# Cross-attention and a gated linear-attention block on 8 cores: x loaded ahead of most of ctx, own-tile copies ahead of the ctx scale, gates moved back

## The chip, the cores and the metric

One Trainium2 chip, all 8 of its cores, each with its own copy of the program and its own 64 of the 512 tokens of each of the 4 positions. The metric is the device time of the slowest core in microseconds, median of the runs. A measurement of this kernel can tell about 2% from no change.

## The reference, cut to what matters

`x` is (4, 512, 512), `ctx` is (4, 512, 512); both are quantised to fp8 with one scale over the whole tensor, so each core has to see all of `x` and all of `ctx` before it can scale its own part.

```
xn    = layernorm(x)
x_dq  = fp8(xn  * 448 / max|xn|)  / scale          # one maximum over the whole of xn
w_dq  = fp8(ctx * 448 / max|ctx|) / scale          # one maximum over the whole of ctx
x     = x + einsum('bmk,bkn->bmn', x_dq, w_dq) + mask
h     = layernorm(x)                               # the block below runs over the 4 positions
h     = silu(h[l-1] * conv_w[:, 0] + h[l] * conv_w[:, 1])
q, k, v, g = silu(h @ Wq), h @ Wk, h @ Wv, h @ Wg  # 16 heads, rotary on q and k
route = argmax(softmax(v . router_w))              # 2 ways; scores weigh q, one-hot selects k
o     = (causal q.k of the same route / count) @ v # per head, 4 positions
o     = (o - mean) / sqrt(var + 1e-5)              # per head
out   = x + (silu(g) * o) @ Wout
```

## The kernel before

Everything is written engine by engine, by hand, in one pass; each engine runs its list in order, and semaphores order the lists against each other. A wait at the head of a list holds all that stands behind it. There are no loops over tiles beyond those below.

**Loads.** SyncE issues all loads in one queue, in the order of `LOADS`: `x` comes in chunks (`x0`, `x1` of two 128x512 tiles, `x2` to `x4` of four), `ctx` in halves of a position (`c0`, `c1` one half, `c2` to `c4` two halves each). Then the centring matrix, the turned v weights, taps, rotary factors and the q/k, gate and output weights.

**Statistics of x (8 chunks of 2 tiles).** ScalarE squares each tile around its mean, with the sum accumulated. The mean comes from one of three places: VectorE's `moments` for chunk 0, GpSimd's `tree` for the chunks in `TREES` (GpSimd adds twice, VectorE's `end_tree` sums the last 128 columns, L397), or an extra ScalarE pass for the others (L227). VectorE takes the largest square of each chunk (`x_max`, L372) and of each ctx half (`ctx_max`, L378). A chain VectorE, TensorE (a matmul that spreads the maximum over the partitions, L725), VectorE, GpSimd (a power, L673) makes the rows' scale `rs` (`s_vpe` at L428 tells that VectorE has done its part). ScalarE makes `val` and `mag` of the two own tiles (L245, L247); VectorE rounds them in `round_up` and `round_down` (L432, L437).

**Scale of ctx.** After the eighth `ctx_max` and a reduction, TensorE spreads the maximum (L743) and VectorE makes `sc` (L446 to L448), which raises `s_sc`. Then ScalarE makes `ctx_z` for each position (`ctx_z_round`, L257) and VectorE `ctx_a` and `ctx_c` (L453, L458). TensorE transposes the own rounded tiles (`turn_own`, L738), ScalarE copies them out in one or two steps (`take_own`, L253), and `attend` multiplies (L759): positions 0 and 1, then 2 and 3.

**v weights.** `centre_wv(0..7)` on TensorE folds the per-head centring and the router into the v weights (L773); `take_wv` on ScalarE copies them out of PSUM. `centre_wv(u)` for u >= 4 waits for `take_wv(u - 4)`.

**Block.** Per 128-row tile (two positions): `add_x1`, `normalise` (L483), `turn_x1` (transposes, L782), `tap_here` (L269), `convolve` (L496), `silu_y` (L277); per position `project_qk`, `project_v`, `project_g` (all L789), `take_qk`, `take_v`, `take_g`, the rotary `turn`, `dot`, `pick`, `share_of`, `weigh` (o of one position), `square_o`, `head_squares`, `gate`, `norm` (z), `turn_z` (L834), `take_zT`, and the output: `project_rows` for positions 0 and 1 (L845), `project_halves(2)` and `(3)` (L858). GpSimd's `choices(0)`, `choices(1)` compare routes and count them; a power (L711, 128x16) gives the inverse roots of the head variances of positions 0 and 1. ScalarE loads its function table anew ahead of the first silu (L320) and of the square root (L344).

**Fillers.** `keep_warm(n)` (L731) and `fill(n)` (L823) are n matmuls of 128 columns whose results nobody reads, on TensorE between real ones; `keep_warm` writes to the bank `ps_spare`.

Of the kernel before, what the change touches and what calls it, by code (L numbers as in the profile page):

```python
# [10 lines left out]
def xattn_ffn_kernel(nc: bass.Bass, x, ctx, mask, w_qk, w_v_turned, w_g, w_o, w_taps, w_routes, c_ident, c_centre,  # L11
# [24 lines left out]
    MOMENTS, TREES = (0,), (3, 5, 6, 7)  # L36
    TREE_END = 128
    SQUARE_ORDER = (0, 1, 2, 3, 4, 5, 6, 7)
    LOADS = ("x0", "c0", "x1", "c1", "x2", "c2", "x3", "x4", "small", "c3", "c4")
# [3 lines left out]
    with ExitStack() as es:  # L43
# [75 lines left out]
        ps_spare = bank[3]  # L119
# [83 lines left out]
        def _(act):  # L203
# [105 lines left out]

            act.wait_ge(s_sc, 1)  # L310
            ctx_z_round(0)
            take_own(0, ((0, 1.0),), s_xqe)
            ctx_z_round(1)
            take_own(0, ((1, 2.0), (2, -2.0)), s_xqs)
            ctx_z_round(2)
            ctx_z_round(3)
            take_own(1, ((0, 1.0),), s_xqe)
            for u in range(4):
                take_wv(u)
# [8 lines left out]
            take_qk(1)  # L328
            take_v(1)
            tap_here(1)  # L330
            take_g(0)
            take_g(1)
            silu_y(2)
            silu_y(3)
            square_o(0, 2)
            take_qk(2)
            take_v(2)
            take_v(3)
            take_qk(3)
            take_g(2)  # L340
            take_g(3)
            take_zT(0)
            take_zT(1)
            nc.scalar.activation(root_warm[:, :], half[:, :], ACT.Sqrt)  # L344
            square_o(2, 1)
            root_heads(2)
            square_o(3, 1)
            take_zT(2)
            root_heads(3)
# [3 lines left out]
        def _(dve):  # L353
# [50 lines left out]
            ctx_max(2)  # L404
            ctx_max(3)
            end_tree(0)
            x_max(2)
            x_max(3)
            end_tree(1)
            x_max(4)  # L410
            end_tree(2)
            x_max(5)
            ctx_max(4)
            end_tree(3)
            x_max(6)
            dve.wait_ge(s_sq, CHUNKS)
# [7 lines left out]
            ctx_max(5)  # L424
# [15 lines left out]

            ctx_max(6)
            link(ctx_max(7))
            nc.vector.tensor_reduce(cmax1[:, :], cmax[:, :], AX, ALU.max).then_inc(s_cmax, 1)
            round_up(0)
# [5 lines left out]
            round_down(0)  # L450
# [165 lines left out]
            add_x1(1)  # L616
            turn(1)
            normalise(1)
            dot(0, 2)
            convolve(1)  # L620
# [4 lines left out]
            weigh(1)  # L625
            head_squares(0, 2)
            turn(2)
            gate(0, 2)
            dot(2, 1)
            norm(0, 2)  # L630
# [4 lines left out]
            weigh(2)  # L635
            weigh(3)
            head_squares(2, 1)
            gate(2, 1)
            invert_root(2)
            norm(2, 1)  # L640
            head_squares(3, 1)
            gate(3, 1)
# [7 lines left out]
        def _(pool):  # L650
# [52 lines left out]
            for t in range(OWN):  # L703
                pool.wait_ge(s_var2, t + 1)
                nc.gpsimd.tensor_tensor(ln2[:, t, 1:2], ln2[:, t, 0:1], mhalf[:, 0:1], ALU.pow).then_inc(s_rstd2, 1)  # L705
                if t:
                    choices(0)
# [7 lines left out]
        def _(pe):  # L715
# [17 lines left out]
            def turn_own(t):  # L733
# [3 lines left out]
                for k in range(K):  # L737
# [6 lines left out]
                             start=True, stop=True).then_inc(s_gc, 1)  # L744
            keep_warm(12)
            turn_own(0)
            keep_warm(26)

            def attend(ls, parts):

# [205 lines left out]
```

## Time and profile before

| what | us |
|---|---|
| median of 3 runs (97.8 to 98.88) | 97.86 |
| the profiled execution | 98.47 |
| its longest span (core 7) | 96.7 |
| spans of cores 0 to 3 | 95.2, 94.7, 94.8, 94.1 |
| spans of cores 4 to 7 | 95.8, 95.6, 95.9, 96.7 |
| mean granted clock of cores 0 to 3 | 1.000 each |
| of cores 4 to 7 | 0.991, 0.991, 0.991, 0.974 |
| TensorE busy on core 7 | 56.0 |
| VectorE | 64.3 |
| ScalarE | 50.2 |
| GpSimd | 20.1 |

A span runs from the first to the last instruction of a core; the time of the execution is longer than the longest span by what lies around it. In the rows below, times are from the start of the core's span, lines are those of the kernel before, and the part in brackets is how long the engine stood before the instruction and what released it.

### The profile page before, as it was taken

The page shows a single profiled execution, that of the slowest core. Times are in us where ns is not written, and L with a number is a line of the kernel's source. Part 1 is how long each engine was busy: PE and PEld are TensorE (multiplying, and loading weights), DVE is VectorE, ACT ScalarE, POOL GpSimd, SP SyncE. Part 2 cuts the span into 40 slices and gives each one's busy share as a digit, 9 for nine tenths or more (in the row PEclk, how much of TensorE's full clock was granted, in tenths as well). Part 3 has the DMA queues.
Part 4 walks back from the last instruction along what each step waited for, and adds up shares of the span by engine and source line. Part 5 has one row for each costly group of instructions (what it writes and reads, how often), then busy time and mean ns, then how long its engine had stood idle before and what let it go on. Part 6 is the DMA issues. An engine that isn't in the chain of part 4 may idle for free.

```text
span 96.7 us, 1319 instructions; the slowest of 8 cores (94.1 to 96.7 us)
## 1 busy us (share of the span) xinstructions
PE 56.0 (58%) x450; PEld 35.1 (36%) x450; DVE 64.3 (67%) x128; ACT 50.2 (52%) x123; POOL 20.1 (21%) x35
## 2 busy tenths in 40 slices
PE   0000000003910049962997999997969999798980
PEld 0000000001200049861456954663636665335440
DVE  1253655196499699799926999729865949994601
ACT  6041296609995901999989971224461331852000
POOL 0000006208393196100002000114007571000000
PEclk9999999999999999999759999999999998899999
DMA  3969999999999869995000000130000000000031
GB/s 56 249 85 263 403 385 312 319 346 328 345 359 284 284 117 326 322 359 234 7 3 0 0 0 0 30 85 0 0 0 0 7 0 0 0 0 0 19 143 54
DMA packets 3495, 13.84 MB, mean 143 GB/s; under 512 B 801, under 2 KB 1441, under 8 KB 2209
## 3 DMA queue, kind: packets, MB, share of 16 engines
q1 hardware_dynamic: 3490, 13.77, 45.5%
q8 instruction: 3, 0.05, 0.2%
q14 instruction: 2, 0.02, 0.1%
HBM read 12.98 MB, written 0.52 MB: 140 GB/s over the span
## 4 chain that ended last, share of the span: by engine, by line
PE 42%; ACT 20%; DMA 16%; DVE 12%; issue 3%; SPq 3%; POOL 1%; ACTq 0%; POOLq 0%; DVEq 0%
PE bank L789 21%; DMA craw<-in_ctx 16%; PE bank L759 7%; ACT squares L233 5%; DVE cmax L378 5%; PE bank L845 4%; PE bank L858 4%; ACT ctx_z L257 4%; DVE xmax L372 2%; PE bank L773 2%; SPq L167 2%; ACT val L245 2%; ACT mag L247 1%; PE bank L834 1%; ACT squares L227 1%
## 5 line engine op out<-in xcount | busy, mean ns | idle before, releaser
L719 PE MATMUL bank<-mask_row,ones 1*64 1x512 f32 x8 | 3.7, 1066 | 23.4 <-DMA mask_row<-in_mask 23.4
L378 DVE TENSOR_REDUCE cmax<-craw 128x1 f32<-128x1024 f32 x8 | 9.5, 1213 | 7.6 <-DMA craw<-in_ctx 7.6
L233 ACT ACTIVATE squares<-X,nmean 128x512 f32<-128x512 f32 x16 | 11.3, 714 | 4.1 <-DVE nmean L390 3.9
L372 DVE TENSOR_REDUCE xmax<-squares 128x2 f32<-128x1024 f32 x8 | 9.7, 1214 | 2.8 <-ACT squares L233 2.8
L719 PEld LDWEIGHTS bank<-mask_row,ones 1*64 1x64 f32 x8 | 0.9, 212 | 24.5 <-issue 24.5
L664 POOL TENSOR_TENSOR tree<-X 128x512 f32<-128x512 f32 x4 | 5.1, 1268 | 21.1 <-DMA X<-in_x 21.1
L789 PE MATMUL bank<-Wqk,y 128*64 128x256 f32 x64 | 7.7, 382 | 0.9 <-ACT y L277 0.8
L257 ACT ACTIVATE ctx_z<-craw,sc 128x2048 fp8e4<-128x2048 f32 x4 | 7.9, 2000 | 0.0
L789 PE MATMUL bank<-Wv,y 128*64 128x264 f32 x64 | 7.6, 386 | 0.0
L789 PE MATMUL bank<-Wg,y 128*64 128x256 f32 x64 | 7.6, 391 | 0.0
L731 PE MATMUL bank<-ident 128*128 128x128 bf16 x74 | 6.5, 265 | 0.0
L731 PEld LDWEIGHTS bank<-ident 128*128 128x128 bf16 x74 | 6.2, 124 | 0.1
L227 ACT ACTIVATE squares<-X 128x512 f32<-128x512 f32 x6 | 3.7, 619 | 4.7 <-DMA X<-in_x 4.7
L705 POOL TENSOR_TENSOR ln<-ln,mhalf 128x1 f32<-128x1 f32 x2 | 1.1, 546 | 22.8 <-DVE ln L479 22.8
L789 PEld LDWEIGHTS bank<-Wqk,y 128*64 128x64 f32 x64 | 4.4, 137 | 3.6 <-ACT y L277 1.5
L789 PEld LDWEIGHTS bank<-Wg,y 128*64 128x64 f32 x64 | 4.6, 139 | 2.4 <-issue 0.2
L789 PEld LDWEIGHTS bank<-Wv,y 128*64 128x64 f32 x64 | 4.5, 137 | 2.6
L725 PE MATMUL bank<-ident,rmax 128*128 128x128 f32 x2 | 0.8, 488 | 8.1 <-DVE rmax L423 8.1
L453 DVE TENSOR_SCALAR ctx_a<-craw,sc 128x2048 fp8e4<-128x2048 f32 x4 | 5.1, 1281 | 0.0
L458 DVE TENSOR_SCALAR ctx_c<-ctx_a 128x2048 fp8e4<-128x2048 fp8e4 x4 | 4.9, 1227 | 0.1
L287 ACT ACTIVATE route<-bank 128x8 f32<-128x8 f32 x4 | 0.7, 178 | 7.8 <-PE bank L789 7.8
L858 PE MATMUL bank<-Wo,X 128*64 128x256 f32 x32 | 3.9, 385 | 0.7 <-ACT X L308 0.7
(121 smaller groups left out, 122.2 us busy)
## 6 DMA issues: line engine op xcount, KB each, us to landing
X<-in_x SPq DMA_DIRECT2D x3, 1024.0 KB, 15.9
craw<-in_ctx SPq DMA_DIRECT2D x3, 1024.0 KB, 19.0
X<-in_x SPq DMA_DIRECT2D x2, 512.0 KB, 6.7
craw<-in_ctx SPq DMA_DIRECT2D x2, 512.0 KB, 9.2
Wvt<-in_w_v_turned SPq DMA_DIRECT2D x1, 1024.0 KB, 24.1
Wqk<-in_w_qk SPq DMA_DIRECT2D x1, 1024.0 KB, 22.2
Wg<-in_w_g SPq DMA_DIRECT2D x1, 1024.0 KB, 24.7
Wo<-in_w_o SPq DMA_DIRECT2D x1, 1024.0 KB, 24.8
```

Of the source, the lines that this page charges most:

```text
L227: ins = nc.scalar.activation(squares[:, n % 3, i % PARTS, :], X[:, i, :], ACT.Identity, accum_out=rsum[:, i:i + 1])
L233: ins = nc.scalar.activation(squares[:, n % 3, i % PARTS, :], X[:, i, :], ACT.Square, bias=nmean[:, i:i + 1], accum_out=None if c in MOMEN ...
L257: nc.scalar.activation(ctx_z[:, l, :], craw[:, l, :], ACT.Identity, scale=sc[:, 0:1], saturate=True).then_inc(s_ctx_z, 1)
L372: nc.vector.tensor_reduce(xmax[:, c * PARTS:(c + 1) * PARTS], squares[:, n % 3, :, :], AX, ALU.max).then_inc(s_xmax, 1)
L378: return nc.vector.tensor_reduce(cmax[:, h:h + 1], craw[:, h // 2, h % 2 * width:(h % 2 + 1) * width], AX, ALU.max, apply_absolute_value=True)
L453: nc.vector.tensor_scalar(ctx_a[:, l, :], craw[:, l, :], sc[:, 0:1], 0.5, ALU.mult, ALU.mult, saturate=False).then_inc(s_ctx_a, 1)
L458: nc.vector.tensor_scalar(ctx_c[:, l, :], ctx_a[:, l, :], HW_MAX / 2, -HW_MAX / 2, ALU.min, ALU.max, saturate=False).then_inc(s_ctx_c, 1)
L664: link(nc.gpsimd.tensor_tensor(here[:, :, :], X[:, at, 0:D // 2], X[:, at, D // 2:], ALU.add))
L731: nc.tensor.matmul(ps_spare[:, 0:P], ident16[:, :], ident16[:, :], start=True, stop=True)
L759: ins = nc.tensor.matmul(ps_x[t][rows(l % 2), :], xqT[:, i, t, at], part_[:, l, k * D:(k + 1) * D], start=of == "z" and k == 0, stop=of == ...
L789: ins = nc.tensor.matmul(ps[rows(h), 0:width], y[:, l // 2, k, rows(l % 2)], w[:, k, h * width:(h + 1) * width], start=k == 0, stop=k == K ...
L858: ins = nc.tensor.matmul(ps_out[l][rows(c), 0:HALF], zT[:, l, j * P + h * TOK:j * P + (h + 1) * TOK], Wo[:, b, c * HALF:(c + 1) * HALF], s ...
```

## The change

It changes only orders, and which chunks have trees:

- Loads: `c2` goes from behind `x2` to behind the small constants, so `x3`, `x4` and the constants come one place earlier. Chunk 4 of x gets its mean from a tree on GpSimd, no longer from a ScalarE pass.
- VectorE, front: `ctx_max(2)` and `(3)` leave their place ahead of the first `end_tree` and stand ahead of the variance and behind the x maximum; `ctx_max(4)` and `(5)` come after the rows' scale; `round_up(0)` and `round_down(0)` come ahead of `ctx_max(7)` and of the ctx scale.
- ScalarE: the copies of own tile 0 stand ahead of the wait for the ctx scale; `take_wv(0..3)` ahead of `ctx_z_round(3)`.
- TensorE, front: 16 warming matmuls and `turn_own(0)` ahead of the ctx maximum instead of 36 ahead and 12 behind it; 24 instead of 26 afterwards; the spare bank is another. `centre_wv(0..3)` ahead of the first attention, `centre_wv(4..7)` ahead of `turn_x1(0)`.
- Block: tile 1 is normalised, transposed and convolved earlier; the gate of position 1 goes behind q and k of position 3, the gate of position 3 behind the transposes of z of positions 0 and 1; `fill(16)` is gone. On VectorE `gate(0, 2)` and `norm(0, 2)` go behind `weigh(2)`; on GpSimd `choices(1)` goes ahead of the power. ScalarE's order follows.

```diff
--- before.py
+++ after.py
@@ -33,10 +33,10 @@
     UP = 2.0 ** 20
     LEAST_MAGIC = 1.5 * 2.0 ** -6 * UP
 
-    MOMENTS, TREES = (0,), (3, 5, 6, 7)
+    MOMENTS, TREES = (0,), (3, 4, 5, 6, 7)
     TREE_END = 128
     SQUARE_ORDER = (0, 1, 2, 3, 4, 5, 6, 7)
-    LOADS = ("x0", "c0", "x1", "c1", "x2", "c2", "x3", "x4", "small", "c3", "c4")
+    LOADS = ("x0", "c0", "x1", "c1", "x2", "x3", "x4", "small", "c2", "c3", "c4")
     X_LOADS = ((0,), (1,), (2, 3), (4, 5), (6, 7))
     CTX_LOADS = ((0,), (1,), (2, 3), (4, 5), (6, 7))
 
@@ -116,7 +116,7 @@
         ps_mask = bank[4], bank[5]
         ps_xq = bank[4], bank[5]
         ps_wv = bank[2], bank[3], bank[6], bank[7]
-        ps_spare = bank[3]
+        ps_spare = bank[5]
         ps_t = bank[4], bank[5]
         ps_qk = bank[0], bank[6], bank[2], bank[6]
         ps_v = bank[3], bank[7], bank[3], bank[7]
@@ -307,16 +307,16 @@
                 act.wait_ge(s_zT, l + 1)
                 nc.scalar.activation(zT[:, l, :], ps_zT[l][:, 0:HALF], ACT.Copy).then_inc(s_zTe, 1)
 
+            take_own(0, ((0, 1.0),), s_xqe)
+            take_own(0, ((1, 2.0), (2, -2.0)), s_xqs)
             act.wait_ge(s_sc, 1)
             ctx_z_round(0)
-            take_own(0, ((0, 1.0),), s_xqe)
             ctx_z_round(1)
-            take_own(0, ((1, 2.0), (2, -2.0)), s_xqs)
             ctx_z_round(2)
+            for u in range(4):
+                take_wv(u)
             ctx_z_round(3)
             take_own(1, ((0, 1.0),), s_xqe)
-            for u in range(4):
-                take_wv(u)
             nc.scalar.activation(silu_warm[:, :], mhalf[:, 0:1], ACT.Silu)
             tap_here(0)
             silu_y(0)
@@ -326,27 +326,27 @@
             take_qk(0)
             take_v(0)
             take_qk(1)
+            tap_here(1)
             take_v(1)
-            tap_here(1)
-            take_g(0)
-            take_g(1)
             silu_y(2)
             silu_y(3)
-            square_o(0, 2)
+            take_g(0)
             take_qk(2)
             take_v(2)
+            square_o(0, 2)
             take_v(3)
             take_qk(3)
+            take_g(1)
+            square_o(2, 1)
             take_g(2)
-            take_g(3)
             take_zT(0)
             take_zT(1)
+            take_g(3)
             nc.scalar.activation(root_warm[:, :], half[:, :], ACT.Sqrt)
-            square_o(2, 1)
+            square_o(3, 1)
             root_heads(2)
-            square_o(3, 1)
+            root_heads(3)
             take_zT(2)
-            root_heads(3)
             take_zT(3)
 
         @block.vector
@@ -401,18 +401,17 @@
             x_max(0)
             ctx_max(1)
             x_max(1)
-            ctx_max(2)
-            ctx_max(3)
             end_tree(0)
             x_max(2)
+            end_tree(1)
             x_max(3)
-            end_tree(1)
+            end_tree(2)
             x_max(4)
-            end_tree(2)
+            end_tree(3)
             x_max(5)
-            ctx_max(4)
-            end_tree(3)
+            end_tree(4)
             x_max(6)
+            ctx_max(2)
             dve.wait_ge(s_sq, CHUNKS)
             nc.vector.tensor_scalar(vpe[:, :], ssq[:, :], 1.0 / D, LN_EPS, ALU.mult, ALU.add).then_inc(s_ssq, 1)
             x_max(7)
@@ -421,7 +420,7 @@
             dve.wait_ge(s_xmax, CHUNKS)
             link(nc.vector.tensor_tensor(ratio[:, :], ratio[:, :], xmax[:, :], ALU.mult))
             nc.vector.tensor_reduce(rmax[:, :], ratio[:, :], AX, ALU.max).then_inc(s_rmax, 1)
-            ctx_max(5)
+            ctx_max(3)
             dve.wait_ge(s_gx, 1)
             link(nc.vector.tensor_reduce(gx[:, :], ps_amax_x[:, 0:P], AX, ALU.max))
             link(nc.vector.tensor_scalar(sx[:, 0:1], gx[:, :], FP8_EPS ** 2, None, ALU.max))
@@ -438,16 +437,18 @@
                                                in1=val[:, t, :], op0=ALU.max, op1=ALU.subtract,
                                                reverse1=True).then_inc(s_xq, 1)
 
+            ctx_max(4)
+            ctx_max(5)
             ctx_max(6)
+            round_up(0)
+            round_down(0)
             link(ctx_max(7))
             nc.vector.tensor_reduce(cmax1[:, :], cmax[:, :], AX, ALU.max).then_inc(s_cmax, 1)
-            round_up(0)
             dve.wait_ge(s_gc, 1)
             link(nc.vector.tensor_reduce(gc[:, :], ps_amax_c[:, 0:P], AX, ALU.max))
             link(nc.vector.tensor_scalar(sc[:, 2:3], gc[:, :], FP8_EPS, 1.0 / FP8_MAX, ALU.max, ALU.mult))
             link(nc.vector.reciprocal(sc[:, 0:1], sc[:, 2:3]))
             dve.sem_inc(s_sc, 1)
-            round_down(0)
 
             def ctx_a_round(l):
                 nc.vector.tensor_scalar(ctx_a[:, l, :], craw[:, l, :], sc[:, 0:1], 0.5, ALU.mult, ALU.mult,
@@ -614,32 +615,32 @@
             ctx_c_round(3)
             turn(0)
             add_x1(1)
+            normalise(1)
             turn(1)
-            normalise(1)
+            convolve(1)
             dot(0, 2)
-            convolve(1)
             pick(0)
             pick(1)
             share_of(0)
             weigh(0)
             weigh(1)
+            turn(2)
+            dot(2, 1)
             head_squares(0, 2)
-            turn(2)
-            gate(0, 2)
-            dot(2, 1)
-            norm(0, 2)
             dot(3, 1)
             pick(2)
             pick(3)
             share_of(1)
             weigh(2)
+            gate(0, 2)
+            norm(0, 2)
             weigh(3)
             head_squares(2, 1)
             gate(2, 1)
+            head_squares(3, 1)
+            gate(3, 1)
             invert_root(2)
             norm(2, 1)
-            head_squares(3, 1)
-            gate(3, 1)
             invert_root(3)
             norm(3, 1)
             add_rows()
@@ -705,11 +706,11 @@
                 nc.gpsimd.tensor_tensor(ln2[:, t, 1:2], ln2[:, t, 0:1], mhalf[:, 0:1], ALU.pow).then_inc(s_rstd2, 1)
                 if t:
                     choices(0)
+            choices(1)
             pool.wait_ge(s_hvar, 1)
             two = slice(0, 2)
             link(nc.gpsimd.tensor_scalar(hvar[:, two, :], hvar[:, two, :], 1.0 / HDV, LN_EPS, ALU.mult, ALU.add))
             nc.gpsimd.tensor_tensor(hrstd[:, two, :], hvar[:, two, :], mhalf[:, :].rearrange("p (l h) -> p l h", l=2), ALU.pow).then_inc(s_hrstd, 1)
-            choices(1)
 
         @block.tensor
         def _(pe):
@@ -738,13 +739,13 @@
                     ins = nc.tensor.transpose(dst[:, k * P:(k + 1) * P], xq[:, t, k * P:(k + 1) * P], ident16[:, :])
                 ins.then_inc(s_xqT, 1)
 
-            keep_warm(36)
+            pe.wait_ge(s_mask, 2)
+            turn_own(0)
+            keep_warm(16)
             pe.wait_ge(s_cmax, 1)
             nc.tensor.matmul(ps_amax_c[:, 0:P], cmax1[:, :].broadcast_to([P, P]), ident[:, :],
                              start=True, stop=True).then_inc(s_gc, 1)
-            keep_warm(12)
-            turn_own(0)
-            keep_warm(26)
+            keep_warm(24)
 
             def attend(ls, parts):
 
@@ -767,6 +768,8 @@
                 pe.wait_ge(s_wvt, 16)
                 if u >= 4:
                     pe.wait_ge(s_wve, u - 3)
+                if u == 2:
+                    pe.wait_ge(s_vpe, 1)
                 if u == 3:
                     pe.wait_ge(s_sc, 1)
                 for j in range(2):
@@ -859,33 +862,32 @@
                                                Wo[:, b, c * HALF:(c + 1) * HALF], start=b == 0, stop=b == K - 1)
                 ins.then_inc(s_E, 1)
 
+            for u in range(4):
+                centre_wv(u)
             attend((0, 1), "zac")
             turn_own(1)
-            for u in range(4):
+            for u in range(4, 8):
                 centre_wv(u)
             turn_x1(0)
-            for u in range(4, 8):
-                centre_wv(u)
             project_qk(0)
             attend((2, 3), "z")
             attend((2, 3), "a")
             attend((2, 3), "c")
             project_v(0)
             project_qk(1)
+            turn_x1(1)
             project_v(1)
-            turn_x1(1)
             project_g(0)
-            project_g(1)
             project_qk(2)
             project_v(2)
             project_v(3)
             project_qk(3)
+            project_g(1)
             project_g(2)
-            project_g(3)
             turn_z(0)
             turn_z(1)
+            project_g(3)
             project_rows()
-            fill(16)
             turn_z(2)
             fill(4)
             project_halves(2)
```

## Rows read from the trace of the kernel before

**Rows 1.** The spans of the cores, with the mean granted clock

```profile
core 0: 95.2 us, clock 1.000
```

**Rows 2.** VectorE of core 0: start, us, line, tiles, count, idle before

```profile
19.14 2.35 DVE L378 TENSOR_REDUCE cmax<-craw 128x1 f32<-128x1024 f32 x2 [3.40 <-DMA craw<-in_ctx]
...
32.95 0.17 DVE L417 TENSOR_SCALAR vpe<-ssq 128x16 f32<-128x16 f32 x1 [0.78 <-ACT squares L233]
...
36.72 0.23 DVE L428 TENSOR_SCALAR vpe<-vpe,sx 128x2 f32<-128x2 f32 x1
36.86 2.34 DVE L378 TENSOR_REDUCE cmax<-craw 128x1 f32<-128x1024 f32 x2
...
40.58 0.29 DVE L446 TENSOR_REDUCE gc<-bank 128x1 f32<-128x128 f32 x1
```

**Rows 3.** The chain that ended last, core 0: start, us, what

```profile
41.35 1.99 ACT ctx_z L257
...
53.59 1.04 ACT conv L269 x4
...
55.12 1.95 PE bank L789 x16
```

**Rows 4.** TensorE of core 0, from 70 us on

```profile
70.67 1.95 PE L789 MATMUL bank<-Wqk,y 128*64 128x256 f32 x16 [0.79 <-ACT y L277]
...
82.52 3.65 PE L845 MATMUL bank<-Wo,X 128*64 128x512 f32 x16 [0.58 <-issue]
86.11 1.07 PE L823 MATMUL bank<-ident 128*128 128x128 bf16 x16
...
90.66 1.95 PE L858 MATMUL bank<-Wo,X 128*64 128x256 f32 x16 [0.47 <-ACT X L308]
```

**Rows 5.** GpSimd of core 0, the trees

```profile
22.21 1.27 POOL L664 TENSOR_TENSOR tree<-X 128x512 f32<-128x512 f32 x1 [4.55 <-DMA X<-in_x]
...
25.26 1.27 POOL L664 TENSOR_TENSOR tree<-X 128x512 f32<-128x512 f32 x1 [0.98 <-DMA X<-in_x]
...
27.29 1.26 POOL L664 TENSOR_TENSOR tree<-X 128x512 f32<-128x512 f32 x1
```

**Rows 6.** TensorE of core 0, 35 to 49 us

```profile
35.88 3.33 PE L731 MATMUL bank<-ident 128*128 128x128 bf16 x36
...
39.77 0.83 PE L731 MATMUL bank<-ident 128*128 128x128 bf16 x12
...
45.77 1.05 PE L759 MATMUL bank<-ctx_z,xqT 128*64 128x512 fp8e4 x8 [1.78 <-ACT ctx_z L257]
...
48.68 0.40 PE L738 MATMUL bank<-ident,xq 128*128 128x128 bf16 x4
```

**Rows 7.** TensorE of core 2

```profile
39.84 1.42 PE L731 MATMUL bank<-ident 128*128 128x128 bf16 x12
```

**Rows 8.** ScalarE of core 0, q of position 3

```profile
77.95 0.28 ACT L282 ACTIVATE craw<-bank 128x128 f32<-128x128 f32 x1 [1.17 <-PE bank L789]
```

**Rows 9.** VectorE of core 0, from 76 us on

```profile
76.36 0.69 DVE L585 TENSOR_TENSOR X<-X,hrstd 128x512 f32<-128x512 f32 x1
...
82.58 0.18 DVE L547 TENSOR_TENSOR coef<-coef,weight 128x32 f32<-128x32 f32 x1
```

**Rows 10.** GpSimd of core 0, the power of the first two variances

```profile
72.54 2.93 POOL L711 TENSOR_TENSOR hrstd<-hvar,mhalf 128x16 f32<-128x16 f32 x1
```

**Rows 11.** Core 7 by stretch: TensorE, VectorE, ScalarE, GpSimd, clock, DMA

```profile
46.75:50.25 3.50, 3.50 (x18) 1.67 (x19) 1.66 (x5) 3.50 (x2) 0.00 (x0) 0.52 0.03 7
...
80.75:85.25 4.50, 3.97 (x24) 1.91 (x22) 4.26 (x11) 2.83 (x7) 0.00 (x0) 0.82 0.00 0
```

**Rows 12.** TensorE of core 7

```profile
45.65 1.05 PE L759 MATMUL bank<-ctx_z,xqT 128*64 128x512 fp8e4 x8 [1.78 <-ACT ctx_z L257]
...
50.12 0.48 PE L738 MATMUL bank<-ident,xq 128*128 128x128 bf16 x4
```

**Rows 13.** TensorE of core 4

```profile
82.81 3.97 PE L845 MATMUL bank<-Wo,X 128*64 128x512 f32 x16 [0.54 <-issue]
```

## The prediction

> **What bounds the kernel now.** I read the spans of the cores first. Core 0 ran at a granted clock of 1.000 and spans 95.2 us [rows 1]; by the table above core 6 spans 95.9 and core 7, the slowest, 96.7. The profiled execution took 98.47 us, 1.77 more than its longest span, and lies 0.6 above the median of 97.86. So I argue on core 0, whose clock never fell, and put the others' losses on top.
>
> Next the order of time on each engine. VectorE stands until `ctx` chunk 2 has landed, then spends 2.35 us on it, and only after that closes the tree that ScalarE's next squares wait for [rows 2]: the x statistics are queued behind a ctx load. They end at 32.95, their scale at 36.96 [rows 2]. VectorE then does the last two ctx maxima, and the ctx scale lets ScalarE start `ctx_z` at 41.35 [rows 2, 3]. From there to the first tap at 53.59 ScalarE never stops: 12.24 us [rows 3]. Later TensorE is the path: it stood 0.79 us before the third q and k at 70.67, and after that runs to the end with short waits [rows 4].
>
> **The x chain: earlier by 2.85 us.** With `x3` and `x4` in the places of `c2` and `x3`, `x3` lands near 19.1, where `c2` lands now, and `x4` near 22.2, where `x3` lands now [rows 2, 5]. GpSimd makes a tree in 2.03 us [rows 5]. Trees of chunks 4 to 7 then end at 21.2, 23.2, 25.25 and 27.3 (the third could start at once, its data being there), each followed by a 0.35 us sum and 1.8 us of squares, so the last squares end near 29.5. VectorE has moved `ctx_max(2)` in front of the variance, which starts at 30.1. From variance to the rows' scale is 4.0 us with one ctx maximum inside, as now [rows 2]: 34.1, against 36.96. ScalarE's `val` and `mag` follow 1.46 us later and are ready at 37.1.
>
> **The ctx scale: later by 1.2 us.** This is where the gain goes. VectorE now has chunks 4, 5 and 6 at 1.17 each [rows 2] (37.5), `round_up(0)` and `round_down(0)` (38.8), then chunk 7 and the reduction: 40.1; now the two chunks end at 39.2 and the reduction 0.2 later. The matmul that spreads this maximum stands on TensorE behind `turn_own(0)`, which waits for 38.8, and 16 warming matmuls. Their price has two ends: 12 of them took 0.83 us on core 0 and 1.42 on core 2, whose engine had not yet reached full rate [rows 6, 7]; 16 are 1.1 or 1.9. Before they start TensorE has been idle since the x maximum at 33, about 5 us. After its idle time before 35.3 it needed 3.33 us for 36 on core 0 [rows 6], where full rate would be 2.5. I take the slow end: 38.85 + 0.45 (four transposes) + 1.75 = 41.05, 0.75 for the matmul, 0.75 for the chain to ScalarE (now 40.58 to 41.35 [rows 2, 3]): `ctx_z` starts at 42.55, 1.2 later than now. The quick end is 41.5.
>
> **ScalarE after it: shorter by 1.45 us.** The three copies of `take_own(0)` (0.48 + 0.97) now come ahead of the scale, in time in which ScalarE waits for it. The four `take_wv` and the table load only change places. 12.24 - 1.45 = 10.79 to the first tap, and 1.53 more to q and k of position 0: 42.55 + 12.3 = 54.9, now 55.1. Front gain 0.2 us. The first four `centre_wv` move ahead of the attention: 1.9 us in a time in which TensorE waits for `ctx_z(1)`. They wait for GpSimd's product and the turned weights, both there by then; if they were late the attention would be too, one for one.
>
> **From position 0 to the third q and k: earlier by 3.4.** VectorE's own chain (0.65 shorter after the scale, `round_down(0)` being ahead of it) gives the last `ctx_c` at 58.5, TensorE arrives there at 58.4. The attention ends at 59.35; `project_v(0)` and `project_qk(1)` take it to 62.9, and `xn` of the second tile is ready at 62.7, because `normalise(1)` now precedes `turn(1)`, which used to hold it behind q and k of position 1. Then the transposes, `project_v(1)` and one `project_g`: q and k of position 2 start at 67.1, taps and silu (66.5) having been done under them, against 70.67 [rows 4]. Of the 3.5, 1.8 is `project_g(1)` moved behind, the rest are the two waits. q and k of position 3 end 7.28 us after those of position 2 start [rows 4, 8]: 74.4, now 77.95.
>
> **From there to the end: 2.7 of it given back.** VectorE's chain from q and k of position 3 to the end of `weigh(2)` is 77.95 to 82.58 [rows 8, 9], 4.63. Now `gate(0, 2)` (0.6) and `norm(0, 2)` (0.7 [rows 9]) stand behind that, so the first two z are ready at 80.35. GpSimd's power (2.93 [rows 10]) behind `choices(1)` ends at 78.7, hidden by 0.9; if `choices(1)` came a microsecond late it would show. TensorE has `project_g(1)` and `project_g(2)`, 3.5 us, and stands from 77.9 to 80.35: a hole of 2.4 us that was not there. Transposes (0.65) and `project_g(3)` (1.8) follow, and `project_rows` starts at 82.8, where it now starts at 82.52 [rows 4]. From there to the last halves it is 8.14 us now [rows 4], less 0.9 for the sixteen filling matmuls, which are gone (1.07 with their end, in the same rows): 90.05, now 90.66. ScalarE's late table load keeps z of position 2 until 86.3, just before TensorE wants it. Net gain 0.6 us. The cores of the second die now end at 95.6 to 96.7; the undisturbed ones among them, at 95.6 to 95.9, less 0.6, and with part of their slower stretch gone, the longest undisturbed span is about 94.9, or 96.7 us with the 1.77.
>
> **The new holes and the clock.** The change makes TensorE wait at two places. One is before q and k of position 0: `centre_wv` 4 to 7 now end at 51.65, where they used to fill the wait for the silu; until 54.9 there are only four transposes, 2.6 us idle. The other is the 2.4 us at 78. What such a hole does is seen on core 7: after 1.78 us idle the granted clock went to half (1.2 GHz) for 3.4 us, mean 0.52 over the stretch [rows 11], and the attention took 4.47 us to the next transpose against 2.91 on core 0, which had the same 1.78 us and kept 2.4 GHz [rows 6, 12]. So 1.78 us idle cost one core of eight 1.56 us, and after 5 to 9 us idle all cores started slow. The two new holes lie between; with transposes in them they span 3.2 and 3.1 us, and the time is that of the slowest of eight cores. I take it that each drops the clock on some cores, and at both places on at least one core. Both stretches that follow (q and k, attention; gate, output rows) are TensorE's and have no slack, so the price is paid in full, 1.3 to 1.75 each, 1.4 in the middle.
>
> **Rivals.**
> *Both falls (my forecast), 42%.* 96.7 + 2.8 = 99.5, own range 98.9 to 100.4.
> *One fall only, 17%.* Core 7 is one of eight at 1.78 us, for it. 98.1.
> *No fall, 14%: the other side.* One mechanism: the 2.4 us hole at 78 and the one at 52 stay below what drops the clock, as 1.78 us did on seven cores. Then only the moved gates count. It decides for a gain once the holes cost less than the 0.6 to 1.1 us won: 96.7.
> *The scale is not late, 12%.* TensorE is up to full rate, or `round_up(0)` comes sooner: `ctx_z` at 41.5, everything 1.05 earlier, no fall: 95.6.
> *A longer slow stretch, 15%.* On core 7 of the second die the clock averaged 0.82 over 4.5 us after a run of projections without a gap [rows 11], and `project_rows` took 3.97 against 3.65 [rows 4, 13]. The change takes away the waits at 65 and 70, so that TensorE runs unbroken from 54.9 to 77.9. If this began 9 us earlier it would cost 9 x 0.23 = 2.1 us on top of one fall or more; a fall that lasts twice 3.4 us, since the hole reaches into it, costs as much. 101.5. The Trainium skill ("TensorE: Matmul & The Clock Gate", section "Seeing it yourself") states such a limit for a die on which three cores run dense matmuls, 13/16 of the clock; 13/16 is 0.81, and the trace's 0.82 agrees with it.
>
> **Numbers.** A measurement of this kernel tells about 2% (2 us) from no change. Forecast 99.5, +1.7%. Low 96.5 takes in the undisturbed case and leaves out the early scale; high 101.5 takes in half of the longest. Above 99.8 lie 0.4 of the first case and the last: 0.32. Below 95.9 lies the early scale: 0.12. The rest, 0.56, is within 2%.
>
> **What would show it.** In the profile after: rows' scale near 34.1; the ctx scale and `ctx_z` near 42.5 with TensorE's matmul the releaser; q and k of position 0 near 54.9, of position 2 at 67 to 69; TensorE waiting some 2.4 us for z of `norm(0, 2)`; granted clock at 0.5 for some 3.4 us after each hole on several cores. If the ctx scale is at or before 41.4, or no core's clock falls after the holes, I am wrong in those steps and the time is under 97.

## The result and the profile after

The change takes 100.91 us (median of 4, 100.19 to 102.1) against 98.37 us of the kernel before, ratio 1.0246, interval [1.0181, 1.0311]. The whole interval lies above 1, so the change is slower; its lower end lies under 1.02, so it is not sure that it is slower by the 2% that this measurement can tell. A ratio is taken over the faster executions of both kernels, without those in which one die ran longer at a lower clock, and so is not the quotient of the medians. Beside the experiments below, on another chip, it gave 1.0212 [1.0152, 1.0271]. The forecast was 99.5 us, 1.7% above the 97.86 us of the kernel before.

The profiled execution took 100.19 us. First its cores: the span and the mean granted clock of TensorE. No core is at 1.000 any more, and the longest span is core 3's, which has the lowest clock.

```profile
core 0: 95.3 us, clock 0.985
...
core 3: 98.4 us, clock 0.951
...
core 7: 97.5 us, clock 0.953
```

The clock by stretch on core 3 (columns as in [rows 11]). The first and the last row are falls to half the clock (1.2 GHz), right behind the two new holes; the middle one is a stretch at 0.81, which all eight cores of this execution had.

```profile
54.75:58.25 3.50, 3.50 (x22) 1.71 (x18) 3.43 (x7) 1.93 (x7) 0.00 (x0) 0.51 0.00 0
68.50:76.00 7.50, 7.50 (x60) 4.62 (x56) 5.00 (x13) 2.08 (x9) 1.03 (x5) 0.82 0.00 0
...
82.00:85.50 3.50, 3.12 (x14) 1.95 (x16) 3.40 (x7) 0.77 (x2) 0.00 (x0) 0.52 0.02 5
```

TensorE of core 3, which answers to [rows 4, 6, 12]. A hole is a stretch in which TensorE stands idle. The holes are the 1.76 us ahead of q and k of position 0 (with 0.98 ahead of the four transposes before it) and the 2.75 us ahead of the transposes of z. The 16 matmuls behind the first take 2.84 us instead of the 1.95 of core 0 below, the 16 of the last gate 2.96 instead of 1.95.

```profile
53.90 2.84 PE L792 MATMUL bank<-Wqk,y 128*64 128x256 f32 x16 [1.76 <-ACT y L277]
...
82.39 1.11 PE L837 MATMUL bank<-ident,X 128*128 128x128 f32 x4 [2.75 <-DVE X L586]
83.43 2.96 PE L792 MATMUL bank<-Wg,y 128*64 128x256 f32 x16
...
93.83 1.95 PE L861 MATMUL bank<-Wo,X 128*64 128x256 f32 x16 [0.47 <-ACT X L308]
```

The same engine on core 0, which had no fall. It has the same two holes, 0.98 and 1.74, and 2.72. Its last output halves start at 90.72, where they started at 90.66 in [rows 4]. Even here nothing is left of what the change wins: the output rows start at 83.12, 0.6 us later than in [rows 4].

```profile
38.17 1.91 PE L732 MATMUL bank<-ident 128*128 128x128 bf16 x16
39.87 0.74 PE L746 MATMUL bank<-ident,cmax 128*128 128x128 f32 x2
...
51.35 0.66 PE L785 MATMUL bank<-ident,xn 128*128 128x128 f32 x4 [0.98 <-DVE xn L484]
53.74 1.95 PE L792 MATMUL bank<-Wqk,y 128*64 128x256 f32 x16 [1.74 <-ACT y L277]
...
66.06 2.06 PE L792 MATMUL bank<-Wqk,y 128*64 128x256 f32 x16
...
74.37 3.67 PE L792 MATMUL bank<-Wg,y 128*64 128x256 f32 x32
80.75 0.66 PE L837 MATMUL bank<-ident,X 128*128 128x128 f32 x4 [2.72 <-DVE X L586]
81.34 1.95 PE L792 MATMUL bank<-Wg,y 128*64 128x256 f32 x16
83.12 3.60 PE L848 MATMUL bank<-Wo,X 128*64 128x512 f32 x16
87.02 0.44 PE L837 MATMUL bank<-ident,X 128*128 128x128 f32 x2 [0.30 <-DVE X L586]
...
90.72 1.95 PE L861 MATMUL bank<-Wo,X 128*64 128x256 f32 x16 [0.47 <-ACT X L308]
```

The front of core 0, VectorE and then ScalarE, which answer to [rows 2, 3]. The rows' scale is done at 32.83, 4.1 us earlier than before. The ctx maximum is reduced at 38.86, but VectorE then stands 1.79 us for the matmul that spreads it, and `ctx_z` starts at 41.41, where it was 41.35.

```profile
29.10 0.16 DVE L416 TENSOR_SCALAR vpe<-ssq 128x16 f32<-128x16 f32 x1
...
32.60 0.23 DVE L427 TENSOR_SCALAR vpe<-vpe,sx 128x2 f32<-128x2 f32 x1
...
38.70 0.16 DVE L446 TENSOR_REDUCE cmax<-cmax 128x1 f32<-128x8 f32 x1
40.65 0.29 DVE L448 TENSOR_REDUCE gc<-bank 128x1 f32<-128x128 f32 x1 [1.79 <-PE bank L746]
```

```profile
41.41 5.79 ACT L257 ACTIVATE ctx_z<-craw,sc 128x2048 fp8e4<-128x2048 f32 x3 [1.43 <-DVEq L451]
```

The end of the chain that ended last, on core 0 (start, us, what). The way from the last gate to the transposes of z of position 2 goes over ScalarE's copy of that gate, its table load and a square, not over TensorE's output rows.

```profile
83.33 0.38 ACT craw L296
...
83.73 1.28 ACT L345
...
85.23 0.32 ACT X L300
...
86.54 0.44 DVE X L586
...
87.02 0.45 PE bank L837 x2
```

### The profile page after: what moved, and what is told of

Read it like the earlier page. It is cut to its first block and busy times, and to the rows that moved or that the text cites. A ratio compares the mean times of both kernels' runs of the same rounds, so it can differ in the third digit from the quotient of the medians.

```text
span 98.4 us, 1219 instructions; the slowest of 8 cores (95.0 to 98.4 us)
## 1 busy us (share of the span) xinstructions
PE 54.5 (55%) x400; PEld 32.9 (33%) x400; DVE 64.6 (66%) x129; ACT 49.0 (50%) x119; POOL 21.9 (22%) x37
## 5 line engine op out<-in xcount | busy, mean ns | idle before, releaser
L792 PE MATMUL bank<-Wqk,y 128*64 128x256 f32 x64 | 9.1, 434 | 1.8 <-ACT y L277 1.8
L665 POOL TENSOR_TENSOR tree<-X 128x512 f32<-128x512 f32 x5 | 6.3, 1265 | 16.0 <-DMA X<-in_x 16.0
L792 PE MATMUL bank<-Wg,y 128*64 128x256 f32 x64 | 8.5, 418 | 0.0
L792 PE MATMUL bank<-Wv,y 128*64 128x264 f32 x64 | 8.5, 417 | 0.0
L792 PEld LDWEIGHTS bank<-Wqk,y 128*64 128x64 f32 x64 | 5.0, 152 | 4.7 <-ACT y L277 2.0
L397 DVE TENSOR_REDUCE tsum<-tree 128x2 f32<-128x256 f32 x5 | 2.1, 421 | 4.2 <-POOL tree L666 4.2
L227 ACT ACTIVATE squares<-X 128x512 f32<-128x512 f32 x4 | 2.5, 623 | 4.0 <-DMA X<-in_x 4.0
L739 PE MATMUL bank<-ident,xq 128*128 128x128 bf16 x8 | 1.0, 260 | 5.8 <-DVE xq L436 5.8
```

The costliest lines, as they stand in the source:

```text
L227: ins = nc.scalar.activation(squares[:, n % 3, i % PARTS, :], X[:, i, :], ACT.Identity, accum_out=rsum[:, i:i + 1])
L397: nc.vector.tensor_reduce(tsum[:, at], tree[:, n % 2, :, 0:TREE_END], AX, ALU.add).then_inc(s_treed, 1)
L665: link(nc.gpsimd.tensor_tensor(here[:, :, :], X[:, at, 0:D // 2], X[:, at, D // 2:], ALU.add))
L792: ins = nc.tensor.matmul(ps[rows(h), 0:width], y[:, l // 2, k, rows(l % 2)], w[:, k, h * width:(h + 1) * width], start=k == 0, stop=k == K ...
```

## The experiments

Theory: the order of the change is worth little by itself, and the two holes on TensorE make its clock fall to half, here called a fall, which the slowest core pays twice. Rivals: the longer stretch at 0.81 is the loss; one half of the change is a loss by its order; the ctx scale is late by VectorE and not by TensorE.

All ratios are to the kernel before, on the same chip; e1 to e4 ran on one chip, e5 to e8 on a second, e9 and e10 on a third. Only the interval of e4 lies wholly more than 2% from 1; the others, where they leave 1 out, show a difference but not one of 2%. The last columns are of the one profiled execution of each kernel, and other executions of it can differ. They count the cores whose clock went to half behind the hole ahead of position 0, and behind that ahead of the transposes of z, read from the granted clock in stretches of a quarter of a microsecond.

| kernel | ratio | interval | first hole | second hole | a stretch at 0.81 |
|---|---|---|---|---|---|
| the change, first result | 1.0246 | [1.0181, 1.0311] | 2 | 1 | 8 cores, from 67 to 72 us on, for 7.5 to 15 us |
| e5, the change again | 1.0212 | [1.0152, 1.0271] | 2 | 8 | none |
| e1, its front alone | 1.0049 | [1.0019, 1.0078] | 7 | no hole | none |
| e2, its block alone | 1.0175 | [1.0142, 1.0208] | no hole (2 ahead of the attention) | 8 | none |
| e3, holes filled by moving work | 0.9891 | [0.9853, 0.9930] | 5, one place earlier | 0 | none |
| e4, ctx maximum ahead | 1.0297 | [1.0253, 1.0341] | 7 | 8 | none |
| e6, fillers only | 0.9956 | [0.9921, 0.9990] | 0 | 0 | none |
| e7, last gate ahead | 0.9932 | [0.9890, 0.9974] | 7 | 0 | 4 cores, from 87 on |
| e8, all together | 0.9748 | [0.9678, 0.9817] | 0 | 0 | 6 cores, from 85 on |
| e9, fillers in the first hole | 1.0063 | [1.0033, 1.0093] | 0 | 6 | none |
| e10, fillers in the second hole | 1.0121 | [1.0081, 1.0161] | 5 | 0 | 2 cores, from 87 on |

**e1, the front half alone.** Loads, trees, ctx maxima, copies, `centre_wv` as in the change; from the first tap on every engine's list as in the kernel before. TensorE's edit, against the change (so are all the diffs below):

```diff
             project_v(0)
             project_qk(1)
+            project_v(1)
             turn_x1(1)
-            project_v(1)
             project_g(0)
+            project_g(1)
             project_qk(2)
...
             project_qk(3)
-            project_g(1)
             project_g(2)
+            project_g(3)
             turn_z(0)
             turn_z(1)
-            project_g(3)
             project_rows()
+            fill(16)
             turn_z(2)
```

> The front half of the change alone (loads, x statistics, ctx scale, copies, weight centring), with the block of the kernel before. My theory (each hole costs a fall of the clock; the order itself is worth little): q and k of position 0 start 1.1 to 1.4 us earlier than in the kernel before, the 2.6 us hole ahead of them drops the clock on some cores (+1.4 on the slowest), the 0.81 stretch is as short as before: 98.0 to 98.8, no change. Rival (the front itself is a loss): over 99.5. Rival (the front hole costs nothing): 97.0.

Measured 97.79 against 97.24; scaled to the 97.86 on which the expectation was built that is 98.4, within 98.0 to 98.8. TensorE of core 0: q and k of position 0 start at 53.51, 1.6 us earlier than in [rows 3] (1.3 earlier than in e2, which has the old front on the same chip: 54.80), and then take 3.55 us at the low clock; v of position 0 starts at 59.56, 6.05 us later. Without a fall that stretch is 4.57 (e6, below): 1.48 us for this fall, and the front's gain is spent on it.

```profile
53.51 3.55 PE L792 MATMUL bank<-Wqk,y 128*64 128x256 f32 x16 [1.75 <-ACT y L277]
...
59.56 1.95 PE L792 MATMUL bank<-Wv,y 128*64 128x264 f32 x16
```

**e2, the block half alone.** The front of the kernel before on every engine, and from the first tap on the change. TensorE's edit behind the ctx scale:

```diff
-            for u in range(4):
-                centre_wv(u)
             attend((0, 1), "zac")
             turn_own(1)
-            for u in range(4, 8):
+            for u in range(4):
                 centre_wv(u)
             turn_x1(0)
+            for u in range(4, 8):
+                centre_wv(u)
             project_qk(0)
```

> The block half of the change alone, with the front of the kernel before: the hole ahead of position 0 is filled again, the one ahead of the first z stays. My theory: one fall fewer than in the change, but the unbroken run of projections brings the longer 0.81 stretch, and the gain of the front is missing: 100 to 100.5, slower than before. Rival (only the falls count, both halves share the loss evenly): 99.3. Rival (the block's orders are harmless): 98.0.

Measured 98.96 against 97.24, 1.75% slower; scaled as for e1 that is 99.6, under the 100 to 100.5 of my theory and nearer to the 99.3 of the first rival. All eight cores fell at the second hole, and the stretch at 0.81 that my theory had did not come. The block half is the greater part of the loss. Its price is not that of the second fall alone: the old front keeps the 1.78 us wait ahead of the attention [rows 6, 12], and cores 1 and 5 fell behind that too. Core 1, which had both falls, has the longest span, 97.3 us. The change's front has `centre_wv` in that wait, which leaves up to 1.55 us of it, and in none of the ten traces that have this front did a core fall there. The clock of core 1 of e2:

```profile
47.00:50.50 3.50, 3.50 (x20) 1.94 (x17) 1.94 (x3) 3.33 (x3) 0.00 (x0) 0.51 0.03 7
81.00:84.50 3.50, 3.26 (x16) 1.99 (x18) 3.29 (x7) 0.77 (x2) 0.00 (x0) 0.52 0.00 0
```

**e3, both holes filled with work that is there.**

```diff
-            for u in range(4, 8):
-                centre_wv(u)
             turn_x1(0)
+            for u in range(4, 8):
+                centre_wv(u)
             project_qk(0)
...
             project_g(2)
+            project_g(3)
             turn_z(0)
             turn_z(1)
-            project_g(3)
```

On ScalarE `take_g(3)` goes ahead of `take_zT(0)`.

> The change with both holes filled by work that is there: centre_wv 4 to 7 behind the first transposes of xn again, and the gate of position 3 ahead of the transposes of z. My theory: no fall (-1.4 to -2.8 on the slowest core) and output rows 1.1 us earlier: 97.3 to 98. Rival (the longer 0.81 stretch is the whole loss, the falls are not): only the 1.1, 99.8. Rival (the denser run of matmuls lengthens the 0.81 stretch by what is won): 100.

Measured 96.37 against 97.24, faster than both kernels; scaled as for e1 that is 97.0, a little under the 97.3 to 98 expected. At the first place the edit missed its aim: with `centre_wv` 0 to 3 already ahead of the attention, moving 4 to 7 behind the transposes only moved the hole. TensorE of core 0 stood 2.83 us ahead of the transposes, and 16 matmuls of `centre_wv` then took 3.63 us instead of 2.02. The second place is filled: 1.01 us is left, and no core fell behind it.

```profile
51.18 0.66 PE L785 MATMUL bank<-ident,xn 128*128 128x128 f32 x4 [2.83 <-DVE xn L484]
51.67 3.63 PE L776 MATMUL bank<-centre,Wvt 128*128 128x132 f32 x16
...
80.73 0.66 PE L837 MATMUL bank<-ident,X 128*128 128x128 f32 x4 [1.01 <-DVE X L586]
```

**e4, the ctx maximum ahead of the warming matmuls.**

```diff
             turn_own(0)
-            keep_warm(16)
             pe.wait_ge(s_cmax, 1)
...
-            keep_warm(24)
+            keep_warm(40)
```

> The change with its sixteen warming matmuls taken from ahead of the ctx maximum and put behind it. My theory: the maximum's matmul starts 1.0 us earlier (it waited on TensorE, not on VectorE), ctx_z and all behind it too, the holes and falls stay: 99.9. Rival (ctx maximum bound by VectorE): nothing, 100.9. Rival (without them TensorE is cold at the attention): 101.5 and more.

Its four executions took 99.91, 100.35, 104.47 and 107.12; the ratio, 1.0297, is that of the first two, and would be 100.8 on the expectation's base, where it had 99.9: a miss. In the last two the mean clock of single cores went down to 0.89 and 0.86; they have no trace, and why is open. The first step came true: `ctx_z` starts at 40.53 on core 0 instead of 41.41 (41.18 in e1, on the same chip), so the maximum had waited on TensorE. But the 40 matmuls took 3.85 us, and with `centre_wv` behind them TensorE came to the attention at 45.16, 0.7 us behind `ctx_z(1)`. q and k of position 0 start at 53.53, 0.2 us earlier than in the change, and the falls took the rest: seven cores had both, on core 0 the first lasted 7 us.

```profile
40.53 5.79 ACT L257 ACTIVATE ctx_z<-craw,sc 128x2048 fp8e4<-128x2048 f32 x3 [0.53 <-DVEq L451]
```

```profile
39.52 3.85 PE L732 MATMUL bank<-ident 128*128 128x128 bf16 x40
...
45.16 1.05 PE L759 MATMUL bank<-ctx_z,xqT 128*64 128x512 fp8e4 x8
...
53.53 3.68 PE L791 MATMUL bank<-Wqk,y 128*64 128x256 f32 x16 [1.74 <-ACT y L277]
```

```profile
52.75:59.75 7.00, 6.22 (x30) 3.15 (x32) 5.57 (x12) 2.68 (x10) 0.00 (x0) 0.51 0.00 0
```

**e5, the change again.** No edit.

> The change itself once more, beside the three that follow. On the chip of the first four runs no core showed the 0.81 stretch. If this chip shows none either: my theory of two falls gives 98.6 to 99.5 against some 97.2 of the kernel before, still slower; a rival by which the 0.81 stretch was the whole loss gives 96 to 97.

Measured 100.26 against 98.4. No core had a stretch at 0.81, all eight fell at the second hole, cores 1 and 6 at both (spans 97.6 and 98.1, the longest). In this execution the loss is there without the slower stretch. On cores 2 and 3 the second fall lasted 7 us; of core 2 the clock, and TensorE from the transposes of z to the first output halves, 9.78 us:

```profile
79.50:86.50 7.00, 6.25 (x26) 3.20 (x28) 3.80 (x7) 2.25 (x5) 0.00 (x0) 0.51 0.01 2
```

```profile
80.25 1.12 PE L837 MATMUL bank<-ident,X 128*128 128x128 f32 x4 [2.75 <-DVE X L586]
81.30 3.68 PE L792 MATMUL bank<-Wg,y 128*64 128x256 f32 x16
...
90.03 1.95 PE L861 MATMUL bank<-Wo,X 128*64 128x256 f32 x16 [0.25 <-ACT X L308]
```

**e6, nothing but fillers.** Each engine's list is the change's; only idle TensorE gets matmuls of 128 columns that nobody reads.

```diff
             for u in range(4, 8):
                 centre_wv(u)
+            for _ in range(12):
+                nc.tensor.matmul(bank[1][:, 0:P], ident16[:, :], ident16[:, :], start=True, stop=True)
             turn_x1(0)
+            for _ in range(24):
+                nc.tensor.matmul(bank[1][:, 0:P], ident16[:, :], ident16[:, :], start=True, stop=True)
             project_qk(0)
...
             project_g(2)
+            for _ in range(38):
+                nc.tensor.matmul(ps_g[3][:, 0:P], ident16[:, :], ident16[:, :], start=True, stop=True)
             turn_z(0)
```

> The change with no order touched, only idle TensorE given work nobody reads: 12 and 24 matmuls of 128 columns around the first transposes of xn, 38 ahead of the transposes of z. My theory: no core's clock falls at either place, and the time is that of an undisturbed core of the change, 95.4 to 96.0, faster than before. Rival (orders, not falls): as the change, 99. Rival (fillers bring the 0.81 stretch or come to lie on the path): 97 to 98.

Measured 97.91 against 98.4, where the change gave 100.26 beside it: 0.9956 / 1.0212, 2.5% less, by matmuls that compute nothing. In the profiled execution no core's clock fell, all eight stand at 1.000. The fillers are not on the path: from the start of `ctx_z` to q and k of position 0 core 0 takes 12.32 us, and 12.33 in the change. The time was not what I expected: 95.4 to 96.0 was reckoned from a kernel before at 97.2, but by ratio too it would be 0.98 to 0.99. Part of this is that the profiled execution (97.41) is the only one of the ten with all cores at 1.000; in the eight others near it two to four cores have a mean clock of 0.98, and one took 101.94. These have no trace, so whether they are falls or stretches at 0.81 is open. TensorE of core 0: 4.57 us from q and k to v of position 0, and 7.18 from the transposes of z to the first output halves, against 9.78 on core 2 of e5: 2.6 us for that fall of 7 us.

```profile
54.90 1.95 PE L792 MATMUL bank<-Wqk,y 128*64 128x256 f32 x16 [0.40 <-ACT y L277]
...
59.47 1.95 PE L792 MATMUL bank<-Wv,y 128*64 128x264 f32 x16
...
77.79 2.29 PE L892 MATMUL bank<-ident 128*128 128x128 bf16 x38
80.61 0.66 PE L837 MATMUL bank<-ident,X 128*128 128x128 f32 x4 [0.52 <-DVE X L586]
...
87.79 1.95 PE L861 MATMUL bank<-Wo,X 128*64 128x256 f32 x16 [0.25 <-ACT X L308]
```

**e7, the last gate ahead.** The second part of e3's edit alone, with `take_g(3)` ahead of `take_zT(0)` on ScalarE:

```diff
             project_g(2)
+            project_g(3)
             turn_z(0)
             turn_z(1)
-            project_g(3)
```

> The change with the gate of position 3 ahead of the transposes of z, nothing else. My theory: the hole there shrinks from 2.7 to 1.0 us, no fall after it, output rows 1.1 us earlier; the hole ahead of position 0 and its fall stay: 95.9 to 96.8. Rival (the second fall is not what costs): only the 1.1 less than the change, 98.

Measured 97.97 against 98.4; by the ratios 2.7% less than the change. No fall at the second hole, now 1.02 us long, and seven at the first. It does as well as e6 although its first fall stays. TensorE of core 0 shows why: from the transposes of z to the first output halves it takes 5.73 us, where e6 takes 7.18, as the last gate and ScalarE's copy of it are done before.

```profile
80.44 0.66 PE L837 MATMUL bank<-ident,X 128*128 128x128 f32 x4 [1.02 <-DVE X L586]
...
86.17 1.95 PE L861 MATMUL bank<-Wo,X 128*64 128x256 f32 x16 [0.25 <-ACT X L308]
```

**e8, all together.** The fillers of e6 in the first hole, e7's order in the second, and at the front `keep_warm(16)` dropped and 20 instead of 24 behind the maximum.

```diff
             turn_own(0)
-            keep_warm(16)
             pe.wait_ge(s_cmax, 1)
...
-            keep_warm(24)
+            keep_warm(20)
```

> Gate of position 3 ahead, fillers around the transposes of xn, no warming matmuls ahead of the ctx maximum's and 20 instead of 24 behind it. My theory: ctx_z at 40.5 (0.9 earlier, kept this time as TensorE is free when ctx_z(1) is ready), no falls, rows 1.1 earlier: 93.4 to 94.5, the fastest. Rival (a cold TensorE at the first attention eats the 0.9): 94.5 to 95.5. Rival (falls do not matter): 97.5.

Measured 95.61 against 98.4: faster than the kernel before by 2.5% and than the change by 4.5% (0.9748 / 1.0212). In microseconds it lies above the 93.4 to 94.5 expected, by the same error of base as in e6. TensorE of core 2: it now stands 0.58 us for `ctx_z` at the attention (in e4 it came late), and the output rows start 3.65 us long and unbroken at 80.60. Six other cores spent their last 10 us at 0.81; cores 2 and 3, which did not, have the shortest spans, 92.5 us, core 0 has 93.6.

```profile
45.29 1.05 PE L759 MATMUL bank<-ctx_z,xqT 128*64 128x512 fp8e4 x8 [0.58 <-ACT ctx_z L257]
...
80.60 3.65 PE L847 MATMUL bank<-Wo,X 128*64 128x512 f32 x16 [0.58 <-issue]
```

**e9 and e10, one hole filled each.** The first two lots of fillers of e6 without the third (e9), and the third without the first two (e10):

```diff
                 centre_wv(u)
+            for _ in range(12):
+                nc.tensor.matmul(bank[1][:, 0:P], ident16[:, :], ident16[:, :], start=True, stop=True)
             turn_x1(0)
+            for _ in range(24):
+                nc.tensor.matmul(bank[1][:, 0:P], ident16[:, :], ident16[:, :], start=True, stop=True)
             project_qk(0)
```

```diff
             project_g(2)
+            for _ in range(38):
+                nc.tensor.matmul(ps_g[3][:, 0:P], ident16[:, :], ident16[:, :], start=True, stop=True)
             turn_z(0)
```

> The change with fillers only around the first transposes of xn (12 and 24 matmuls). My theory: the first fall is gone, the second stays on nearly all cores (1.3 to 1.7 us): 1.0% over the kernel before, where the change lies 2.1 to 2.5% over it and the one with both holes filled 0.4% under it. Rival (the front's fall hardly counts, since few cores had it beside the second): 2% over.

> The change with fillers only ahead of the transposes of z (38 matmuls). My theory: the second fall is gone, the first stays on some to seven of the cores, and as the slowest core counts that is 1.4 to 1.8 us: 1.2% over the kernel before. Rival (the second fall is the whole loss): 0.3% under it.

e9 gave 1.0063, where I expected 1.0% over the kernel before; e10 gave 1.0121, where I expected 1.2%. Beside e6 (0.9956) the second fall alone costs 1.07% and the first alone 1.65%, together 2.7%; the change lies 2.6% over e6. The two add up, though these ratios come from two chips and each has 0.3 to 0.6% of its own.

## Why the prediction was right, and where its terms were off

**Right: the mechanism and the sign.** Two holes, a fall of the clock behind each, both on one core: core 3 had both and ended 3.1 us behind core 0 (98.4 and 95.3), where the forecast put 2.8 on top of the undisturbed core. e6 shows that the loss goes when the idle time is filled and every order stays, e9 and e10 that each hole has its own price: 1.65% and 1.07%, or 1.6 and 1.1 us, where the sum had 1.4 us each.

**The x chain** gained 4.1 us, not 2.85. `x3` landed so that the second tree could start at 18.3 (I had taken 19.1), the last squares ended 0.7 earlier, and the variance started at 29.10, not 30.1; the 4.0 us from variance to scale were 3.7, as the product of maxima took 0.27 instead of 0.53.

**The ctx scale** was to be 1.2 us late and was 0.06 late. This step was 1.1 us off: the prediction named 41.4 as the sign that it was wrong, and 41.41 stands on that line. So the front gained 1.4 us at q and k of position 0 (53.74 against 55.12 in [rows 3]), not 0.2. The step was right in what holds the scale: VectorE stood 1.79 us for a matmul that waited behind sixteen slow ones (1.70 from their start to the maximum's). Its start was 1.1 us too late in my sum, as it was built on the x chain. e4 and e8 show the rest of the step: without the sixteen the scale is 0.9 to 1.1 us earlier.

**The two holes** were to be 2.6 and 2.4 us idle; core 0 has 0.98 + 1.74 = 2.72 and 2.72. On cores 4 to 7 of this execution the second is 2.0 us, as TensorE came to it later at 0.81. q and k of position 2 were to start at 67.1 and did at 66.06.

**The clock between them** was my rival of 15%, and in the first result it came on top: all eight cores at 0.81 for 7.5 us or more. On core 0 it made 8.31 us of the way from q and k of position 2 to the gate of position 1 (66.06 to 74.37), 7.01 in e6 (67.22 to 74.23): 1.3 us. It does not explain the loss, as the profiled execution of e5 had none of it and took 99.92, and e5 as a whole lost 2.1%.

**The tail** had a step that failed. I let the table load of the square root end just before TensorE wants z of position 2. In the change it is on the path: copy of the last gate, table load, square, root, z, and TensorE stands 0.30 us ahead of its transposes. From the start of the output rows to the last halves core 0 takes 7.60 us (83.12 to 90.72) where I had 7.25. The last gate behind the transposes of z is bad twice, by the hole ahead of it and by what ScalarE does behind it.

**The undisturbed gain** was to be 0.6 us, by terms that were off and cancelled in part. On core 0 everything from the scale to q and k of position 2 came 1.0 to 1.2 us earlier than in my sum, since the scale did. The transposes of z were to start at 80.35 and did at 80.75, so 1.4 was given back, 1.3 of it by the stretch at 0.81; the tail took 0.3 more. That the forecast came so near is in part luck: the early scale made up for a stretch at 0.81 to which I gave 15%. The ratio of e6 is not the undisturbed gain, as the kernel before is itself disturbed: in 16 of its 19 executions on that chip one to three cores have a mean clock of 0.98, the same as the cores of e1 with one fall of 3.4 us; core 7 in [rows 11, 12] fell so ahead of the attention. Where all eight cores stood at 1.000, the kernel before took 97.53 and 97.71 and e6 97.41: a gain of 0.1 to 0.3 us, from three executions.

**What stays open.** Behind the second hole only one core of eight fell in the first result, but eight of eight in e2, e4 and e5 and six in e9, where the hole is 2.74 or 2.75 us on every core. In the first result it is that long on one or two cores only: 2.72, 2.63, 2.52 and 2.75 us on cores 0 to 3, of which core 3 fell, and 1.99 or 2.00 on cores 4 to 7, of which none did. A shorter hole goes with fewer falls, but all these cores had also been at 0.81 shortly before it, or still were. Which of the two counts was not tried. Why chips and executions differ in the 0.81 stretch at all is open too.

## What to carry to other kernels

Before you move work to another place in TensorE's list, write down what TensorE does in each microsecond after the move, and where it will stand idle. A wait of 2.7 us cost 1.1 to 1.7% of this kernel, more than all that the new order won. A hole is cheap to close, by real work first (it also took 1.4 us off the tail), else by matmuls nobody reads; but count those against the moment at which the next real matmul is ready, as 40 of them were 0.7 us too many and 20 were not. With eight cores the slowest sets the time, so a fall on one core is enough.

## What the runs showed of the hardware that I had not expected

- A fall to half the clock can last 7.0 us and not 3.4: the second on cores 2 and 3 of e5 (79.5 to 86.5, mean 0.51), the first on core 0 of e4. So did one fall in each of e9 and e10 and two in e7. From the transposes of z to the first output halves core 2 of e5 took 9.78 us instead of 7.18.
- More cores fell behind the longer waits, but no length told of a single core whether it would: behind 1.78 us it was one core of eight in the kernel before and two in e2, behind 2.74 us six to eight (e2, e4, e5, e9), and behind 1.02 us none (e7).
- The 0.81 stretch is no fixed property of the kernel: eight cores for 7.5 to 15 us in one execution of the change, none in another. The Trainium skill ("TensorE: Matmul & The Clock Gate", section "Seeing it yourself") puts 13/16 of the clock to a die on which three cores run dense matmuls. The level agrees with the 0.82 measured over 7.5 us on core 3.
- GpSimd's power of 128x16 took 2.93 us in [rows 10] and 3.39 in the change on core 0, where it runs beside VectorE's `dot`, `pick` and `weigh`. The cause was not tried. GpSimd of core 0 in the change:

```profile
75.16 3.39 POOL L713 TENSOR_TENSOR hrstd<-hvar,mhalf 128x16 f32<-128x16 f32 x1
```
